# Mixture-of-experts rows fetched by owner lists and summed in device memory, and projections and norms in groups of four tiles

## What was changed

Projection and norm: tiles go in groups of four. Transposes fill whole 512-column banks, the residual is added 512 columns at a time, the small norm operations act on four columns at once, and ScalarE scales the rows. The router's product for a group is issued inside this stage. For cross attention the key loads are issued before the queries are stored, and the query loads once the first four of the query parts are stored.

Experts: the normed stream is stored in `xnD` and, as the start of the sum, in `sumD`. VectorE spreads each slot number into one-hot digits; TensorE multiplies them to the token that owns each slot and, in a second product, to its gate. GpSimd gathers each tile's rows from `xnD` by these owners, four tiles deep. The second layer's result gets its expert's bias and its gate on VectorE and is added to its rows of `sumD` by an indirect DMA with an add, 46 of them, each issued once the one before has landed. The sum is loaded in four pieces and normed in groups of four. The diff, cut to its core (the new tiles and semaphores are left out):

```diff
+                def load_keys(h, c):
+                    head = bass.ds(h * D, D)
+                    ld = A.loaded[c]
+                    for g in range(2):
+                        k = KF32[64 * g + BIAS_ROWS:64 * g + M_ROWS, c, 0:plan.nk * P]
                         sp.dma_start(k[0:2 * D, :], ksrc[0:1, head, :].to_broadcast([2, D, plan.nk * P])).then_inc(ld, 16)
                         sp.dma_start(k[2 * D:3 * D, :], ksrc[1, head, :]).then_inc(ld, 16)
...
                 for h in range(RING):
-                    load(h, h)
+                    load_keys(h, h)
+                    if alibi:
+                        load_queries(h, h)
                 if alibi:
                     store_parts(PREP1[16:], 16)
+                else:
+                    store_parts(PREP2[0:4], NPREP)
+                    stored(NPREP + 4)
+                    for h in range(RING):
+                        load_queries(h, h)
+                    store_parts(PREP2[4:], NPREP + 4)
+                    stored(NPREP + len(PREP2))
                 place_shift(0, 0)
...
+            stored(NPREP)
             attention_loads(XA, CROSS, qxD, kxD)
+            sp.wait_ge(s_blank, 1)
+            for rows_ in (xnD, sumD):
+                sp.dma_start(rows_[N:ROWS, :], blank[:, :]).then_inc(s_xnd, 16)
+            for t in range(TT):
+                sp.wait_ge(s_xn, TT + t + 1)
+                for rows_ in (xnD, sumD):
+                    sp.dma_start(rows_[t * P:(t + 1) * P, :], X[:, t, :]).then_inc(s_xnd, 16)
 
...
-                if i == 0:
-                    sp.wait_ge(s_disp, 16 * 2 * TT)
-                sp.dma_start(XS[:, b, :, :], xsD[i * SB:(i + 1) * SB, :].rearrange("(j p) c -> p j c", p=P)).then_inc(s_xs[b], 16)
+                if i >= 2:
+                    sp.wait_ge(s_yrd, (i - 1) * HB2)
+                sp.dma_start(b2E[:, b, :], b2[bass.ds(e, 1), :].to_broadcast([P, C])).then_inc(s_w2[b], 16)
+            for i in range(NTILES):
+
+            sp.wait_ge(s_add, 16 * HB2 * NTILES)
+            for g in range(TT // 4):
+                sp.dma_start(AT[:, 4 * g:4 * g + 4, :],
+                             sumD[4 * g * P:4 * (g + 1) * P, :].rearrange("(t p) c -> p t c", p=P)).then_inc(s_fin[g], 16)
...
-            pool.wait_ge(s_xn, 2 * TT)
-            for t in range(TT):
-                for k in range(2):
-                    pool.indirect_dma_start(xsD[:, :], bass.IndirectOffsetOnAxis(ap=slot[:, k, t:t + 1], axis=0),
-                                            X[:, t, :], None).then_inc(s_disp, 16)
-            for n in range(2 * TT):
-                if n >= 4:
-                    pool.wait_ge(s_mix, n - 3)
-                pool.indirect_dma_start(YG[:, n % 4, :], None, ysD[:, :],
-                                        bass.IndirectOffsetOnAxis(ap=slot[:, n % 2, n // 2:n // 2 + 1], axis=0)).then_inc(s_yg[n % 4], 16)
...
+            def gather(i):
+                for j in range(HB2):
+                    blk = i * HB2 + j
+                    pool.indirect_dma_start(XS[:, i % XSLOTS, j, :], None, xnD[:, :],
+                                            bass.IndirectOffsetOnAxis(ap=owner[:, blk:blk + 1], axis=0)).then_inc(s_xs[i % XSLOTS], 16)
+            pool.wait_ge(s_xnd, 16 * 2 * (TT + 1))
+            pool.wait_ge(s_idx, 1)
+            for i in range(XSLOTS):
+                gather(i)
+            for i in range(NTILES):
+                if i + XSLOTS < NTILES:
+                    pool.wait_ge(s_xst, i + 1)
+                    gather(i + XSLOTS)
+                for j in range(HB2):
+                    blk = i * HB2 + j
+                    if blk:
+                        pool.wait_ge(s_add, 16 * blk)
+                    pool.wait_ge(s_ysv, blk + 1)
+                    pool.indirect_dma_start(sumD[:, :], bass.IndirectOffsetOnAxis(ap=owner[:, blk:blk + 1], axis=0),
+                                            YS[:, i % 2, j, :], None, compute_op=ALU.add).then_inc(s_add, 16)
...
+                def project(g):
+
+                    pe.wait_ge(s_att, b0 + CT * (g + 1))
+                    if g:
+                        pe.wait_ge(s_pjr, (call * NG + g) * 2)
+                    for q in range(GT4):
                         for k in range(CT):
-                            mm = pe.transpose(B[s % 2][:, k * P:(k + 1) * P], AT[:, s, k * P:(k + 1) * P], idf[:, :])
-                        mm.then_inc(s_tr, 1)
-                    t = s - 1
-                    if 0 <= t < TT:
-                        pe.wait_ge(s_att, b0 + t + 1)
-                        if t >= 2:
-                            pe.wait_ge(s_xn, b0 + t - 1)
+                            mm = pe.matmul(B[2 + q // 2][:, q % 2 * C:(q % 2 + 1) * C], ATT[:, g % 2, k, q * P:(q + 1) * P],
+                                           w[:, k, :], start=(k == 0), stop=(k == CT - 1), skip_group_check=True)
+                        if q % 2:
+                            mm.then_inc(s_pj, 1)
...
+                def turn_stream(g):
+
+                    pe.wait_ge(s_xn, call * TT + GT4 * (g + 1))
...
+                    for k in range(CT):
+                        for q in range(GT4):
+                            mm = pe.transpose(B[4 + k][:, q * P:(q + 1) * P], X[:, GT4 * g + q, k * P:(k + 1) * P], idf[:, :])
+                        mm.then_inc(s_xt, 1)
+                def router(g):
+
+                    pe.wait_ge(s_xts, b0 + CT * (g + 1))
+                    for t in range(GT4 * g, GT4 * (g + 1)):
                         for k in range(CT):
+                            mm = pe.matmul(B[7][:, t * E:(t + 1) * E], XT[:, k, t * P:(t + 1) * P], rS[:, k, :],
+                                           start=(k == 0), stop=(k == CT - 1), skip_group_check=True)
+                    if g + 1 == NG:
+                        mm.then_inc(s_log, 1)
+
+                turn_heads(0)
+                for g in range(NG):
+                    if g + 1 < NG:
+                        turn_heads(g + 1)
+                    project(g)
+                    if g >= 2:
+                        turn_stream(g - 2)
+                    if call and g >= 3:
+                        router(g - 3)
+                for g in range(NG - 2, NG):
+                    turn_stream(g)
+                    if call:
+                        router(g - 1)
+                if call:
+                    router(NG - 1)
...
+            for n in range(2 * TT):
+                if n % 8 == 0:
+                    pe.wait_ge(s_hot, n // 8 + 1)
+                mm = pe.matmul(B[0][:, 0:NBLK], OL[:, n, :], OV[:, 0, n, :], start=(n == 0), stop=(n + 1 == 2 * TT))
+            mm.then_inc(s_own1, 1)
+            pe.wait_ge(s_gtv, 1)
+            for n in range(2 * TT):
+                mm = pe.matmul(B[1][:, 0:NBLK], OL[:, n, :], OV[:, 1, n, :], start=(n == 0), stop=(n + 1 == 2 * TT))
+            mm.then_inc(s_own2, 1)
+            pe.wait_ge(s_idx, 1)
+            pe.wait_ge(s_gateS, 1)
...
+                for g in range(NG):
+                    p = g % 2
+                    act.wait_ge(s_grp, call * NG + g + 1)
+                    act.activation(varG[:, p, 1, :], varG[:, p, 0, :], ACT.Sqrt).then_inc(s_gsd, 1)
+                    if g + 2 < NG:
+                        save_heads(g + 2)
+                    act.wait_ge(s_gsc, call * NG + g + 1)
+                    for q in range(GT4):
+                        act.activation(X[:, GT4 * g + q, :], X[:, GT4 * g + q, :], ACT.Identity, bias=varG[:, p, 5, q:q + 1],
+                                       scale=varG[:, p, 4, q:q + 1]).then_inc(s_xn, 1)
+                    if g >= 1:
+                        save_stream(g - 1)
+                save_stream(NG - 1)
...
+            def group_norms(call):
+
+                for g in range(NG):
+                    p = g % 2
+                    for h in range(2):
+                        t0 = GT4 * g + 2 * h
+                        y = X[:, t0:t0 + 2, :].rearrange("p t c -> p (t c)")
+                        dve.wait_ge(s_pj, (call * NG + g) * 2 + h + 1)
+                        dve.tensor_tensor(y, B[2 + h][:, :], y, ALU.add).then_inc(s_pjr, 1)
+                    dve.wait_ge(s_pjr, (call * NG + g + 1) * 2)
+                    for q in range(GT4):
+                        link(dve.bn_stats(statsG[:, q, :], X[:, GT4 * g + q, :]), s_ln)
+                    for q in range(GT4):
+                        link(dve.bn_aggr(aggG[:, p, q, :], statsG[:, q, :]), s_ln)
+                    dve.tensor_scalar(varG[:, p, 0, :], aggG[:, p, :, 1], EPS, None, ALU.add).then_inc(s_grp, 1)
+                    dve.wait_ge(s_gsd, call * NG + g + 1)
+                    link(dve.reciprocal(varG[:, p, 2, :], varG[:, p, 1, :]), s_ln)
+                    link(dve.tensor_tensor(varG[:, p, 3, :], varG[:, p, 2, :], varG[:, p, 2, :], ALU.mult), s_ln)
+                    link(dve.tensor_tensor(varG[:, p, 3, :], varG[:, p, 3, :], varG[:, p, 0, :], ALU.mult), s_ln)
```

(156 more changed lines are left out.)

167 lines of the change are left out of this document (47 added, 120 removed).

## The program it belongs to

```python
def reference(x, ctx, ...):            # x [1, 2048, 256], ctx [1, 1601, 256], float32
    # self attention: 16 heads of 16, RoPE on q and k, linear distance bias, no hidden keys
    x = layernorm(x + attn(x, qkv_w, slopes) @ proj_w.T + proj_b)
    # cross attention: 16 heads, keys and values from ctx
    x = layernorm(x + xattn(x, ctx, Wq, Wk, Wv) @ Wo.T)
    # mixture of experts: 8 experts, hidden size 1024, two of them for each token
    router_logits = einsum('bth,eh->bte', x, router_w)
    topk_values, topk_indices = top_k(router_logits, 2)
    topk_weights = softmax(topk_values)
    h1 = gelu(einsum('bth,efh->btef', x, w1) + b1)
    expert_outputs = einsum('btef,ehf->bteh', h1, w2) + b2
    mixed = sum(take(expert_outputs, topk_indices) * topk_weights)
    return layernorm(x + mixed)
```

## Where the time went without the edit

| what | value |
|---|---|
| median time of the runs | 2447.13 us |
| span of the profiled execution | 2413.0 us |
| TensorE matmul busy | 1915.3 us (79%) |
| VectorE busy | 1425.2 us (59%) |
| ScalarE busy | 1166.9 us (48%) |
| self attention's projection and norm | 960.4 to 1027.4 us |
| queries for cross attention, stored and loaded | 1028.6 to 1070.7 us |
| cross attention's projection and norm | 1747.4 to 1813.4 us |
| router logits | to 1827.2 us |
| gates and slots | to 1844.4 us |
| rows scattered, first tile loaded | to 1889.2 us |
| 23 expert tiles | to 2335.1 us |
| rows gathered and added | to about 2380 us |
| last norm and output | to 2413.0 us |

### One profiled run, no edit

How to read it: one execution, slowest core, us unless ns; L and a number is a source line. 1 busy time by engine, 2 the same in 40 slices (tenths; PEclk the granted TensorE clock), 3 DMA queues, 4 the chain that set the end, 5 groups by cost and what they waited for, 6 DMA issues and landing times.

```text
span 2413.0 us, 34121 instructions
## 1 busy us (share of the span) xinstructions
PE 1915.3 (79%) x10020; PEld 996.1 (41%) x10020; DVE 1425.2 (59%) x2550; ACT 1166.9 (48%) x2280; POOL 303.5 (13%) x532
## 2 busy tenths in 40 slices
PE   6738999999999998558888888888755688888860
PEld 2423333333333332324333333333234577777750
DVE  6328998998989991548888878788154000000016
ACT  1111777777777777113777767677710211111110
POOL 5112222322222312000000000000003100000013
PEclk9865999999999999766999999999975798889885
DMA  6420001000100100030000000100004433333332
GB/s 228 137 87 1 22 23 38 28 23 30 36 23 25 39 4 1 0 110 12 29 25 31 22 32 21 33 20 18 1 1 159 155 131 131 131 131 131 131 97 83
DMA packets 82958, 143.64 MB, mean 60 GB/s; under 512 B 11124, under 2 KB 60941, under 8 KB 80573
## 3 DMA queue, kind: packets, MB, share of 16 engines
q1 hardware_dynamic: 79498, 133.16, 16.2%
q0 software_dynamic: 3296, 8.54, 1.1%
HBM read 105.87 MB, written 35.14 MB: 58 GB/s over the span
## 4 chain that ended last, share of the span: by engine, by line
PE 58%; DVE 17%; DMA 8%; issue 7%; SPq 3%; ACT 3%; POOL 3%; DVEq 0%; POOLq 0%; ACTq 0%
PE banks L796 16%; PE banks L786 14%; PE banks L748 10%; PE banks L945 8%; DMA XS<-xsD 6%; DVE CM L1140 5%; PE banks L859 2%; PE banks L933 2%; PE banks L702 2%; ACT XT L998 2%; DVE wset L1147 2%; DVE skip L1147 2%; DVE CM L1143 1%; POOL xsD L681 1%; POOL YG L688 1%
## 5 line engine op out<-in xcount | busy, mean ns | idle before, releaser
L998 ACT ACTIVATE XT<-banks 128x512 f32<-128x512 f32 x1240 | 671.5, 600 | 367.3 <-PE banks L786 257.2
L748 PE MATMUL banks<-oper 52*128 52x512 f32 (+1 forms) x2048 | 719.6, 448 | 113.0 <-DVE CM L1140 58.2
L786 PE MATMUL banks<-oper 54*128 54x512 f32 x1856 | 692.7, 456 | 41.3 <-ACT XT L998 20.3
L1140 DVE TENSOR_REDUCE CM<-banks 128x1 f32<-128x804 f32 x512 | 486.7, 991 | 132.5 <-PE banks L748 132.4
L786 PEld LDWEIGHTS banks<-oper 54*128 54x128 f32 x1856 | 316.7, 187 | 415.2 <-ACT XT L998 250.0
L748 PEld LDWEIGHTS banks<-oper 52*128 52x128 f32 x2048 | 345.0, 197 | 341.1 <-DVE CM L1140 192.5
L998 ACT ACTIVATE late<-banks 128x512 f32<-128x512 f32 x616 | 337.5, 600 | 110.3 <-PE banks L786 93.4
L796 PE MATMUL banks<-XT,VS 128*32 128x512 f32 x2480 | 338.1, 617 | 2.6 <-ACT XT L998 1.4
L1297 DVE COPY YS<-banks 128x256 f32<-128x256 f32 x46 | 19.5, 424 | 456.7 <-PE banks L945 456.7
L1053 ACT ACTIVATE HID<-banks,b1E 128x256 f32<-128x256 f32 x184 | 77.3, 471 | 267.6 <-PE banks L933 267.6
L945 PE MATMUL banks<-W,HID 128*128 128x256 f32 x736 | 199.3, 439 | 0.0
(11 more groups left out here) (174 smaller groups left out, 1577.0 us busy)
## 6 DMA issues: line engine op xcount, KB each, us to landing
W<-in_w1T_dram SPq DMA_DIRECT2D x23, 1024.0 KB, 7.2
W<-in_w2T_dram SPq DMA_DIRECT2D x23, 1024.0 KB, 5.8
oper<-kD SPq DMA_DIRECT2D x32, 256.0 KB
oper<-kxD SPq DMA_DIRECT2D x32, 208.0 KB
xsD<-YG SPq DMA_DIRECT2D x1, 5888.0 KB, 19.1
XS<-xsD SPq DMA_DIRECT2D x23, 256.0 KB, 6.9
ysD<-YS SPq DMA_DIRECT2D x23, 256.0 KB, 6.1
qD<-parts SPq DMA_DIRECT2D x8, 512.0 KB, 2.8
```

The lines of the kernel that those rows point to most:

```text
L748: mm = pe.matmul(slot[:, n * QB:n * QB + ch], QO[64 * g:64 * g + M_ROWS, c2, col:col + P], KO[64 * g:64 * g + M_ROWS, c2, k0:k0 + ch], sta ...
L786: pe.matmul(bank, KO[64 * g:64 * g + S_ROWS, c, b * P:(b + 1) * P], QO[64 * g:64 * g + S_ROWS, c, q0:q0 + QB], start=True, stop=True).then ...
L998: act.activation(PT[(c * plan.nu + u) % PRING], S[(c * plan.nu + u) % SBANKS], ACT.Exp).then_inc(A.exps, 1)
L1140: dve.tensor_reduce(CM[:, a, b:b + 1], slot.rearrange("p (n k) -> p n k", n=2)[:, :, 0:ch], AX.XY, ALU.max).then_inc(A.freed, 1)
```

## Expected

Outside the untouched attention loops, it took TensorE's waits for other engines and loads as the bound; 29 + 29 + 10 + 14 + 20 + 80 + 42 = 224 us gave 2223 us, with an allowance 2232 us, range 2190 to 2295 us.

## On the chip

New time over old: 0.892, so faster.

The changed kernel takes 2179.3 us (median of 4 runs, 2171.6 to 2201.0) beside 2447.7 us for the kernel before on the same chip: the ratio is 0.892, with a 95% interval of 0.887 to 0.896. The prediction was 2232 us with a range of 2190 to 2295 us; the direction is right, and the time lies 11 us under the range. Ratios leave out the few runs that were over 1.5% above the fastest run of their kernel.

The account below looks back on a forecast made before the run.

Parts of the forecast that it names:

- The expert tiles: 23 expert tiles: TensorE's 96.1 us idle for the next tile's rows disappears, loop from 446 to about 365 us, 80 us saved.
- a little quicker if the clock holds: Expert tiles: the matmuls, 199.3 and 165.5 us, remain and may run slightly faster at a held clock; no size given.
- The adds in memory: Expert tiles: two adds per tile, one behind the other, stay hidden if one takes less than about 7 us.
- the allowance for them: Whole kernel: some time allowed for the adds in memory, taking the forecast from 2223 to 2232 us.
- the feared mechanism: Expert tiles: chained adds in memory take longer than the tiles and set the loop's time, 690 us instead of 446.
- the strongest way to slower: Expert tiles: chained adds need some 15 us each, loop 690 us instead of 446, kernel near 2550 us; slower 0.04.
- The groups of four: Both projection and norm stages: small operations cost a quarter, TensorE's work sets the pace; 29 us each, router another 10.
- Early keys: Before cross attention: early key loads take most of a 15.78 us load off the chain, 14 us saved.
- From gates to the first tile: Logits to first expert tile: one-hot digits, two products and first gather replace 32 scatters; 40 us for 62, 20 saved.
- The end: Behind the tiles: 32 gathers and single-tile norm, 78 us, become two adds, a load, grouped norm, about 36; 42 saved.

## Looking back

### Why the prediction was wrong, and where it was right

**The expert tiles: right mechanism, term too small, and the main cause.** The prediction said that the 96.1 us in which TensorE waits for the next tile's rows disappear, that the matmuls themselves remain, and that the loop falls from 446 to about 365 us, which is the sum of the two layers' busy times before (199.3 + 165.5). The loop fell from 444.0 to 330.3 us. The cause is where the load of the next tile's rows stood in the DMA queue: in the kernel before with these loads alone moved ahead in it (and four row buffers for it), the tiles took 331.5 us and the kernel 107 us less, the largest part of the gain of 268 us.

The step that failed is the size of this term, 80 us against 113.7. Two things make up the 113.7 us. The idle time was smaller than I took it: 30.4 of the 96.1 us stood in front of the first tile, and 65.7 us inside the loop. The clock gave more: the second layer fell from 199.3 to 162.5 us and the transposes from 21.5 to 14.3 us, 44 us for the same products. The waits had brought the clock down to 1.2 GHz for part of most tiles (17 of the 20 second layers behind a wait took over 8 us instead of 6.91), and without them it stays up (granted clock 0.83 before, 1.00 after). I wrote "a little quicker if the clock holds" and gave it nothing in the sum. Making the changed kernel wait 5 us and more in each tile, with no work added, brought the term back: 114 us of idle time came with 45 us of slower products, and the kernel took 2359.9 us. The Trainium skill, "TensorE: Matmul & The Clock Gate", section "HAM oscillation — how this bites in real kernels", describes this pattern: a loop that waits for a DMA in every turn keeps falling back to the lower clock. The traces agree: one product of the second layer took 439 ns on average with the waits and 379 ns without. The size moves between executions: in a second profile of the kernel before the tiles took 433.9 us, and the clock term is 35 us instead of 44.

**The adds in memory: right, and the allowance for them was not needed.** I held 46 chained adds to be hidden if one takes less than about 7 us, and added 9 us to the sum all the same. Two adds of a tile were issued 3.9 to 4.8 us apart in 22 of 23 tiles, each once the one before had landed, and TensorE never waited for them: it was busy for 240.00 of 240.00 us in the tiles. With every add done twice the tiles took 444.0 us, 4.8 us per add, and the kernel 2336.0 us. So the feared mechanism is real, and two adds, some 8 to 10 us, left a margin of 4 to 6 us in a tile of 14.25 us. No row stood behind the 15 us per add of the strongest way to slower.

**The groups of four: right in size.** Predicted 29 + 29 + 10 us, measured 34.2 + 39.9 us in the changed kernel. Put alone into the kernel before, both stages went down by 68 us. I took TensorE's own work for the limit; the trace shows VectorE's chain of additions and statistics still sets the pace, at 5.56 us per group instead of 16.5 us for four single tiles.

**Early keys: right for the keys, wrong for the order beside them.** The prediction said that most of a 15.78 us load leaves the chain, 14 us. The stage got 5.0 us shorter. The key loads did leave the chain: between two kernels that store all queries first and differ in the place of the key loads alone, the early ones brought the first scores 10.3 us forward. But the change also put twelve query loads in front of the second half of the query stores, which then landed 14.63 us after issue, and VectorE could not start its first maximum before. With the queries loaded after all stores that maximum came 32.5 us after the first query product instead of 38.2. In the time of the whole kernel neither edit can be told from zero.

**From gates to the first tile: half.** I estimated 40 us where 63.9 stood, with no row behind the 40; it took 53.3. The two one-hot products took 13.9 us each, one behind the other on the path: 64 TensorE instructions each, at half clock. Moving the second behind the first layer of the first tile started the tiles 10.3 us earlier but made them 12 us longer, and the kernel took 2186.2 us, so nothing was left.

**The end: right.** 42 us predicted, 46.5 measured; two adds, a load and the grouped norm take 31.4 us where 32 gathers and the single norms took 77.9.

**Where the last 25 us are.** The stages give 243 us, the timed medians 268. The profiled execution of before (2413 us) was 34 us quicker than its timed runs, that of after 8 us. A second profile of before took 2431.6 us, 18.6 us more: 22.4 us more in cross attention (699.1 instead of 676.7 us) and 4.6 us more before it, 1.6 us more in the second norm, 10.1 us less in the tiles; near the end of cross attention it ran at about half clock for some 70 us. Over the profiles of all kernels the stretch from the first maximum or score to the next projection was 676 to 699 us. The timed runs of the kernel before point the same way: 21 of them on three chips go from 2412.8 us at a mean granted clock of 0.882 to 2467.7 us at 0.856, about 20 us for each 0.01, and the first profile of before stood at 0.884. What decides in which executions the clock falls is open, and that this explains all of the 25 us is argued, not shown. With 114 us in place of 80 for the tiles, and the allowance of 9 us left out, the same sum gives 2447 - 258 = 2189 us, within 10 us of the measured time. That the time came out under the range and not just inside it hangs on the 25 us too: the stages' 243 us alone would give 2204 us.

### What to carry to other kernels

A short idle stretch that comes back in every turn of a TensorE loop can be worth more than its length (here those of about 3 us and more were, those under 2 us were not): compare the mean time of the same matmul in that loop with one at full clock, and add the difference over all of them to the gain. Look first at the order of one queue. Here a small load that could have been issued long before sat behind waits of other tiles, and twelve loads issued early delayed the stores behind them. A busy chain beside the limiting engine is free up to the limiting engine's turn, so state its length per turn and the margin.

### What the runs showed of the hardware

An indirect add of 128 rows of 1 KB to device memory took 1.59 us of GpSimd; two in a chain were issued 3.9 to 4.8 us apart in 22 of 23 tiles of the changed kernel, and in the kernel with every add done twice the tiles ran at 4.8 us per add. A 128x128 by 128x46 product in float32 appeared as two instructions of 426 ns at half clock. In the kernel whose tiles waited for the second layer's weights, idle stretches of 0.8 to 2.0 us (14 of them) left the second layer at full clock, and of six of 2.0 to 2.6 us four did not. In the kernel before, stretches of some 3.3 us on average, up to 4.4, left it slower in 17 of 20 tiles, and in the kernel whose tiles waited for the first layer's weights, stretches of 5.1 to 6.5 us left it slower behind every one of them. At the end of cross attention the clock was at half for some 30 to 85 us in 11 of 12 profiles, though TensorE was busy for 70% or more of every 10 us there, and at full in one; this I had not expected and can't explain.
